# NF4 phases of a fused attention and FFN kernel: gate and up by token half

**Profile.** The page is one execution under the profiler, slowest core; times in us unless marked ns, Lnnn a source line. Parts: engine busy times, 40 slices in busy tenths (PEclk is TensorE's granted clock), DMA queues, the critical chain, the costliest instruction groups (busy, mean ns, idle before and its releaser), DMA issues.

```text
span 537.4 us, 6450 instructions
## 1 busy us (share of the span) xinstructions
PE 519.3 (97%) x2313; PEld 428.4 (80%) x2313; DVE 444.4 (83%) x515; ACT 328.3 (61%) x454; POOL 102.3 (19%) x110
## 2 busy tenths in 40 slices
PE   1899999999999999999999999999999999999997
PEld 1778888778888888888888888887888888888886
DVE  6999987988886998965898988998989889874446
ACT  2989968466645655446558557966876575464310
POOL 1301003503100310022003121300310031004590
PEclk9999999999999999999999999999999999999999
DMA  8999905045722391059237995933482377027503
GB/s 337 398 401 403 368 2 168 10 129 98 166 71 67 61 233 62 0 99 227 46 80 159 243 216 102 194 81 74 76 160 69 74 159 145 24 52 159 140 20 137
DMA packets 31743, 76.72 MB, mean 143 GB/s; under 512 B 3872, under 2 KB 7296, under 8 KB 31584
## 3 DMA queue, kind: packets, MB, share of 16 engines
q1 hardware_dynamic: 21632, 57.42, 34.2%
q0 software_dynamic: 9792, 18.88, 20.3%
q10 hardware_dynamic: 288, 0.02, 0.0%
HBM read 53.23 MB, written 2.10 MB: 103 GB/s over the span
## 4 chain that ended last, share of the span: by engine, by line
PE 74%; DVE 14%; ACT 6%; issue 5%; DMA 1%; SPq 0%; DVEq 0%; ACTq 0%
PE gate_pair L1631 20%; PE up_ps L1631 20%; PE down_pair L1672 9%; PE up_ps L1672 9%; PE down_ps L1672 6%; PE side_ps L1713 2%; DVE acc L1305 2%; DVE scan_w L1083 1%; PE down_pair L1584 1%; PE up_ps L1790 1%; PE gate_pair L1790 1%; PE down_pair L1790 1%; ACT sign_rest L713 1%; DVE base L1164 1%; DMA xn<-in_x 1%
## 5 line engine op out<-in xcount | busy, mean ns | idle before, releaser
L1631 PE MATMUL up_ps<-xT,gu 128*128 128x512 f32 x648 | 152.8, 390 | 1.2 <-DVE h L1218 1.1
L1631 PE MATMUL gate_pair<-xT,gu 128*128 128x512 f32 x624 | 148.5, 390 | 0.5 <-DVE gu L1155 0.5
L1631 PEld LDWEIGHTS up_ps<-xT,gu 128*128 128x128 f32 x648 | 121.3, 188 | 28.0 <-DVE h L1218 2.9
L1631 PEld LDWEIGHTS gate_pair<-xT,gu 128*128 128x128 f32 x624 | 117.0, 188 | 25.2 <-DVE gu L1155 0.9
L660 POOL DMA_DIRECT2D y<-y_part x64 | 55.4, 880 | 327.2 <-ACT y_part L813 325.9
L800 ACT ACTIVATE h<-up_ps 128x512 fp32r<-128x512 f32 x52 | 31.1, 598 | 118.5 <-DVE up_ps L1213 62.2
L864 ACT ACTIVATE ramp<-codes,bend_bias 128x1536 f32<-128x1536 uint8 x56 | 88.2, 1580 | 0.0
L1305 DVE SCALAR_TENSOR_TENSOR acc<-ramp,acc 128x1536 f32<-128x1536 f32 x42 | 73.6, 1753 | 4.9 <-ACT ramp L864 4.2
L1672 PE MATMUL down_pair<-h,dn 128*128 128x512 f32 x249 | 60.8, 389 | 0.0
L1672 PEld LDWEIGHTS down_pair<-h,dn 128*128 128x128 f32 x249 | 46.7, 188 | 9.8
L1218 DVE TENSOR_TENSOR h<-up_ps,h 128x512 fp32r<-128x512 f32 x52 | 35.8, 688 | 20.8 <-ACT h L800 20.6
(11 more groups left out here) (222 smaller groups left out, 649.1 us busy)
## 6 DMA issues: line engine op xcount, KB each, us to landing
y<-y_part POOLq DMA_DIRECT2D x64, 256.0 KB, 4.3
scale<-in_scales SPq DMA_DIRECT2D x28, 384.0 KB, 5.4
scan_w<-in_w SPq DMA_DIRECT2D x15, 512.0 KB, 11.5
base<-in_mean SPq DMA_DIRECT2D x9, 768.0 KB, 5.2
scan_mean<-in_mean SPq DMA_DIRECT2D x9, 512.0 KB, 10.5
silu_gate<-in_mean SPq DMA_DIRECT2D x6, 512.0 KB, 12.7
codes<-in_codes SPq DMA_DIRECT2D x14, 192.0 KB, 5.3
xn<-in_x SPq DMA_DIRECT2D x4, 512.0 KB, 4.9
```

Of the source, the lines that this page charges most:

```text
L1631: last = nc.tensor.matmul(ps[:, :], w[:, w_part, hc * P:(hc + 1) * P], xT[:, x_part, hc, th * HALF:(th + 1) * HALF], start=(hc == 0 and w_ ...
```

**Timings so far.**

| what | value |
|---|---|
| median of 3 runs | 539.62 us (539.37 to 541.8) |
| the profiled execution: time, span | 539.19 us, 537.4 us |
| TensorE matmul busy | 519.3 us (97%) |
| TensorE weight load busy | 428.4 us (80%) |
| VectorE busy | 444.4 us (83%) |
| ScalarE busy | 328.3 us (61%) |
| mean granted TensorE clock | 1.0 of full speed |

**Reference program.**

```python
def _dequant(codes, scales):          # NF4[codes] * scales, blocks of 64
    w = NF4[codes].reshape(O, I // 64, 64) * scales[:, :, None]
    return w.reshape(O, I)

attn = (q + k + v) / 3.0
x1 = x + _lin_lora(attn, _dequant(codes_attn[3], scales_attn[3]), ...)
g = _lin_lora(x1, _dequant(codes_gu[0], scales_gu[0]), A4, B0)   # gate
u = _lin_lora(x1, _dequant(codes_gu[1], scales_gu[1]), A5, B1)   # up
h = silu(g) * u
d = _lin_lora(h, _dequant(codes_down, scales_down), A_down, B_down)
s = x1 + d
...
return x + s * silu(ffn(xn))
```

**Patch.** In NF4 phases TensorE does gate and up of the first token half, and then gate and up of the second. VectorE's and ScalarE's orders there are rewritten. `nf4_scale` of a phase's third step moves from the end of the phase to the next stage, between `h_make` and `h_low` of the second half.

```diff
 # ScalarE, phase(k)
+                if k >= B0:
+                    steps(k, 1, 0, 1)
+                    silu(k, 0)
+                    split(k)
+                    h_high(k, 0)
+                    steps(k, 1, 1, 2)
+                    silu(k, 1)
+                    steps(k, 1, 2)
+                    return
 # VectorE
+            def third_scale(k):
+                for s in NF4_STEPS[k][1][2:3]:
+                    nf4_scale(s)
+
+            def half_phase(k):
+                if BEFORE[k] == k - 1:
+                    h_make(k - 1, 1)
+                    third_scale(k - 1)
+                    h_low(k - 1, 1)
+                rank_part(k)
+                steps(k, 1, 0, 1)
+                if k in SPLIT_IN:
+                    gu_low(SPLIT_IN[k])
+                h_make(k, 0)
+                if k - 1 in LATE_PHASES:
+                    late_low_rows(LATE_PHASES.index(k - 1))
+                if k in SPLIT_IN:
+                    dn_low(SPLIT_IN[k])
+                h_low(k, 0)
+                steps(k, 1, 1, 2)
+                for s in NF4_STEPS[k][1][2:3]:
+                    nf4_bend(s)
+
             def phase(k):
+                if k >= B0:
+                    half_phase(k)
+                    return
 # VectorE, down_stage(g)
+                if BEFORE.get(stage, 3) in NF4_STEPS and g >= FFN_GROUPS:
+                    third_scale(BEFORE[stage])
 # TensorE
+            def half_phase(k):
+                project(k, GATE, 0)
+                aside(k, 0)
+                project(k, UP, 0)
+                project(k, GATE, 1)
+                project(k, UP, 1)
+
             def phase(k):
+                if k >= B0:
+                    half_phase(k)
+                    return
```

**After the run.** The edit cost 0.54% of the run time.

| | before | after |
|---|---|---|
| median | 540.8 us (10 runs, 539.37 to 541.8) | 543.51 us (10 runs, 542.24 to 544.91) |
| ratio to before | 1 | 1.0054, 95% interval 1.0037 to 1.0071 |
| span of the profiled execution | 537.4 us | 542.9 us |
| TensorE, start of chunk 14 | 293.97 us | 296.50 us |
| from there to the start of its last group of matmuls | 239.06 us | 242.09 us |

What follows compares the result with a forecast made beforehand. The prediction took TensorE to bound the kernel, with VectorE, which feeds it, becoming later. Losses of 1.1 us at chunk 19 and 1.2 us in chunks 20 to 22 summed to +2.3 us, 541.9 us, range 539.7 to 545.0.

Steps and rivals of the forecast that it cites:

- TensorE bounds the stretch: Where the change acts, TensorE sets the time; matmuls and weight loads stay, and 24 matmuls take 5.4 us in either order.
- At most 1 us to give back: Reordering can recover only TensorE's one listed wait, 0.6 us before one UP bank, and the hesitation ahead of it.
- A new wait for the ramp in most phases: VectorE waits for ScalarE's second ramp, computed after the first half's high half of h: a wait like 0.77 us.
- The third ramp's extra wait: A third ramp, queued on ScalarE behind the second SiLU, adds some 0.3 us.
- Fewer waits of VectorE for the high half: The earlier low half of h saves VectorE one 0.66 us wait in the phases with two steps.
- 1.2 us of lag by chunk 16: VectorE's lag makes chunk 19's gu split 0.8 us too late; the UP half behind starts at 373.5, not 372.5: +1.1 us.
- The next down stage absorbs the lag: The down stage behind chunk 19 takes up the rest of VectorE's lag.
- +1.2 us in chunks 20 to 22: VectorE loses 2.3 us again; a low half of h had 1.1 us before its UP half, so about 1.2 us shows.
- Later phases have slack: Behind chunks 20 to 22 the new order costs nothing more.
- The moved scaling lands before the low half of h of the second token half: On VectorE, moving the scalings removes no work and places them ahead of that low half; no size given.
- The sum, +2.3 us: The losses at chunk 19 and in chunks 20 to 22 together, giving 541.9 us.
- The rival: Half order gives enough slack to hide all lag, and the one old wait goes too: 538.7 us; no separate chance given.

**Why the prediction was nearly right, and which terms it missed.**

The main cause of the slowdown is the order on ScalarE. In an NF4 phase the changed kernel computes the ramp for VectorE's second dequantisation step only behind the high half of h of the first token half, and that high half waits for VectorE; before the change the ramp stood ahead of it. VectorE then stands idle for the ramp, some 0.78 us in most phases. Its waits for a ramp grew from 6.5 us in 13 places to 13.2 us in 22, and it was already late in these phases. The stretch from TensorE's start of chunk 14 to the start of its last group of matmuls grew by 3.03 us, from 239.06 to 242.09 us. With that ramp moved ahead of the high half, and nothing else, the same stretch fell to 237.57 us, and the kernel took 0.9974 times the kernel before (0.9952 to 0.9995).

The Trainium skill says in "TensorE: Matmul & The Clock Gate", section "Architectural detail: the array is 16× 32×32, not 1× 128×128", that ScalarE and VectorE are strict FIFO, first in, first out. The traces agree: the same ramp started at 308.15 us behind a high half that had waited 2.43 us, and at 305.01 us once it stood ahead of it.

Point by point:

- TensorE bounds the stretch and the same matmuls take the same time in either order: right. With TensorE alone back in the old order, the changed kernel took 242.11 us over the stretch instead of 242.09.
- At most 1 us to give back: mis-sized. With the ramp moved the kernel has no listed wait of TensorE's matmuls, and its stretch is 1.49 us below that of the kernel before. The missing 0.45 us lies in the down stage behind chunk 19, which took 17.50 us before and 17.05 there. The prediction read only waits that the listing puts to the matmuls; this one it puts to a weight load, 0.5 us for the low half of h, and the matmuls show it only as a longer stage.
- A new wait for the ramp in most phases: right, 0.78 us in chunks 14 and 15, 0.69 in chunk 16, none in chunks 17 and 18, and 0.77 or 0.78 again from chunk 19 to 25. The third ramp's extra wait, put at 0.3 us, was 0.19 in chunk 18.
- Fewer waits of VectorE for the high half, as the low half of h comes earlier in its queue: right, 14.0 us in 21 places before, 10.2 in 16 after.
- 1.2 us of lag by chunk 16, a gu split too late for chunk 19, then a later second UP half, +1.1 us: right within 0.15 us. Counted from the start of chunk 14, VectorE was 1.05 us late at the end of chunk 16 and 1.24 us late at the gu split for chunk 19. The gate of chunk 19 waited 0.71 us, and the next down stage began 0.97 us later than before.
- The next down stage absorbs the lag: right for TensorE, and it did more. It was 0.39 us shorter than before (17.11 against 17.50 us), as the weight load's wait of the kernel before is not listed there any more. The prediction had no term for this.
- +1.2 us in chunks 20 to 22: the mechanism was right, and the listed wait of the UP half for the low half of h was 1.26 us. The size was 1.58 us, as a wait costs more than its listed idle time: the UP half started 4.14 us after the twelve matmuls before it instead of 2.72, and the down stage 2.90 us after the UP half instead of 2.72.
- "Later phases have slack": this step failed. The down stage behind chunk 22 lost 0.89 us. Its low-rank matmuls write the gate banks and must wait until ScalarE has read them with a SiLU, and the new order puts that SiLU behind the high half and the ramp too. The prediction followed VectorE's queue to its end but not ScalarE's. With this one SiLU put ahead of the high half the stretch took 241.36 us, 0.73 us less. The last 0.2 us of that stage stayed; a weight load there then waited 0.31 us for a low half of h.
- The moved scaling lands before the low half of h of the second token half: true as a place, and a gain rather than a cost. With it put back at the end of its phase the stretch took 244.10 us, 2.01 us more. Moved, it fills the 0.66 us in which VectorE waits for the high half; that is shown for the first 0.86 us, and 0.67 us more were a wait of low-rank matmuls for a SiLU in the next down stage.
- The sum, +2.3 us: measured +3.03 us over the stretch. The terms were +1.1, +1.2 and 0 where 0.97, -0.39, 1.58 and 0.89 stood. That the shorter down stage and the larger loss in chunks 20 to 22 nearly cancel is luck, and the missing 0.7 us is the stage behind chunk 22. The predicted 541.9 us also started from a median of 539.62 us in three runs, where ten gave 540.8; the measured 543.51 us lies in the range all the same.
- The chances: within 0.5% was called the likeliest, 0.60. The measured 0.54% lies just outside, where 0.37 stood, and its interval, 0.37% to 0.71%, takes in both.
- The rival, that the half order gives slack enough to hide all lag, 538.7 us: it did not come true. With TensorE's half order alone, on the old orders of the other engines, the stretch took 243.89 us, 4.83 us more than before, as it overwrites the first UP bank 2.7 us earlier. Yet with the ramp moved ahead of the high half the lag is hidden, and the kernel took 538.92 us.

What stays open is whether the half order is worth anything once the ramp is moved: the kernel with the ramp moved and TensorE in the old order was not run.

**What to carry to other kernels.**

In a queue that works in written order, an instruction that waits for another engine holds back all behind it, so work whose inputs are long ready (here a ramp of loaded codes) belongs ahead of the instruction that waits, above all if the engine waited for needs it next. When an order is changed, follow every engine's queue to its last consumer: here the same high half held up a ramp for VectorE and a SiLU for TensorE's banks, in different stages. And test a rewritten order call by call. Of the moves made at once here, the scaling's filled a gap (2.01 us), TensorE's half order was neutral beside the new orders of the other engines (0.02 us) and dear without them (4.83 us), and one misplaced ramp cost 4.52 us, more than the whole loss.

**What the runs showed of the hardware.**

The first projection of a run, 24 matmuls of 512 columns that start near 20.8 us, took 5.71 us in the profiled execution before and 7.76 us after, from the same code. In the seven profiled executions it took 5.68 to 5.72 us in four and 7.27 to 7.76 us in three, and chunk 14 started near 294.0 us in the four and near 296.5 us in the three. Between 20.80 and 22.80 us nine matmuls fall in the one and five in the other, while the granted clock is listed as 1.00 in both and the DMA share is equal within 0.01. The windows (us, busy and count of PE, PEld, DVE, ACT and POOL, granted clock, DMA share, GB/s), before and then after:

```profile
20.80:22.80 2.00, 2.00 (x9) 1.66 (x10) 2.00 (x4) 2.00 (x6) 2.00 (x2) 1.00 1.06 402
22.80:24.80 2.00, 2.00 (x11) 1.65 (x10) 2.00 (x3) 1.04 (x2) 0.01 (x1) 1.00 1.02 401
```

```profile
20.80:22.80 2.00, 2.00 (x5) 1.61 (x6) 2.00 (x4) 2.00 (x6) 2.00 (x2) 1.00 1.06 406
22.80:24.80 2.00, 2.00 (x7) 1.52 (x6) 2.00 (x3) 1.02 (x2) 0.06 (x1) 1.00 1.01 399
```

No row says why the matmuls are fewer: the clock column does not show a lower clock, so the cause is not settled. The Trainium skill says in "TensorE: Matmul & The Clock Gate", section "What's actually happening", that the number of slow matmuls at a kernel's start varies from run to run; the 5.71 and 7.76 us fit that.

The longer projection is not all of the 2.53 us. VectorE reads a sum that TensorE computes behind it, so it starts 2.0 us later on the split for the next matmuls, and in the profile after that split takes 1.16 us instead of 0.69, beside a GpSimd instruction that started at 33.30 us. The rows of VectorE, before and then after, and that of GpSimd after:

```profile
30.31 0.16 DVE L1140 TENSOR_SCALAR coeff<-side_ps 128x1 f32<-128x1 f32 x1 [0.48 <-PE side_ps L1604]
31.96 0.69 DVE L1155 TENSOR_TENSOR gu<-unit_st,gu 128x512 fp32r<-128x512 f32 x1
```

```profile
32.33 0.16 DVE L1149 TENSOR_SCALAR coeff<-side_ps 128x1 f32<-128x1 f32 x1 [2.42 <-PE side_ps L1641]
33.97 1.16 DVE L1164 TENSOR_TENSOR gu<-unit_st,gu 128x512 fp32r<-128x512 f32 x1
```

```profile
33.30 1.29 POOL L646 TENSOR_TENSOR unit_st<-unit_st 128x512 f32<-128x512 f32 x1 [6.62 <-DMA unit_st<-in_mean]
```

In the other two executions with a long projection (7.29 and 7.27 us) the same split took 1.58 and 1.69 us and ended within 0.2 us of the same moment, 35.1 us. So chunk 14 started within 0.2 us of the same time in all three, though their projections differ by 0.5 us. That GpSimd's instruction is what stretches the split is not shown by a run.
